# The bias tiles of the first attention: another place, and rounded among the turning units

**Profiler page.** How to read it: one execution, slowest core, us unless ns; L and a number is a source line. 1 busy time by engine, 2 the same in 40 slices (tenths; PEclk the granted TensorE clock), 3 DMA queues, 4 the chain that set the end, 5 groups by cost and what they waited for, 6 DMA issues and landing times. The chain is left out here.

```text
span 777.4 us, 12187 instructions
## 1 busy us (share of the span) xinstructions
PE 715.2 (92%) x4588; PEld 564.2 (73%) x4588; DVE 460.9 (59%) x1158; ACT 310.2 (40%) x637; POOL 227.3 (29%) x251
## 2 busy tenths in 40 slices
PE   3999999998988999999999998988998999999997
PEld 2687786676864776677868677755866888888886
DVE  3157668856447664477841456367747466656665
ACT  4536533116524652565422126433744323141320
POOL 4230005114432001030041143322003547565571
PEclk9968999999999999999999999999999999999999
DMA  9422010100000000210000040000000212222001
GB/s 228 130 57 72 2 59 1 42 1 0 2 1 0 1 2 1 87 44 2 2 1 17 25 153 2 1 1 1 1 1 1 84 68 77 77 77 78 0 1 41
DMA packets 15179, 27.98 MB, mean 36 GB/s; under 512 B 3029, under 2 KB 10470, under 8 KB 14097
## 3 DMA queue, kind: packets, MB, share of 16 engines
q1 hardware_dynamic: 14672, 27.04, 11.2%
q0 software_dynamic: 448, 0.17, 0.1%
HBM read 22.92 MB, written 4.27 MB: 35 GB/s over the span
## 5 line engine op out<-in xcount | busy, mean ns | idle before, releaser
L690 PE MATMUL ps<-ident_r 128*128 128x512 f32 x430 | 148.9, 451 | 5.9 <-DVE slots_k_tok L1732 5.0
L539 POOL TENSOR_TENSOR rstd<-veps,half_neg 128x1 f32<-128x1 f32 x57 | 31.1, 553 | 333.1 <-DVE veps L1570 333.1
L1628 DVE TENSOR_REDUCE neg_max<-ps 98x2 fp32r<-98x392 f32 (+3 forms) x168 | 96.1, 577 | 46.5 <-PE ps L1071 16.9
L1272 ACT ACTIVATE shared_work<-ps 128x512 f32<-128x512 f32 (+2 forms) x144 | 75.9, 531 | 75.6 <-PE ps L869 51.3
L690 PEld LDWEIGHTS ps<-ident_r 128*128 128x128 f32 x430 | 79.2, 202 | 21.9 <-DVE slots_k_tok L1732 7.7
L710 PE MATMUL ps<-yP,w_high 128*128 128x512 f32 x288 | 83.2, 398 | 3.3 <-DVE w_low L1875 2.4
L655 POOL TENSOR_TENSOR h_low<-he,h_high 128x512 fp32r<-128x512 f32 x48 | 61.9, 1293 | 66.3 <-DVE h_high L1907 49.9
L1480 ACT ACTIVATE silu<-ps 128x512 f32<-128x512 f32 x48 | 28.7, 598 | 117.4 <-PE ps L710 117.4
L1903 DVE TENSOR_TENSOR he<-ps,silu 128x512 f32<-128x512 f32 x48 | 33.1, 690 | 58.3 <-ACT silu L1480 44.6
L710 PEld LDWEIGHTS ps<-yP,w_high 128*128 128x128 f32 x288 | 53.5, 190 | 16.4 <-issue 3.8
L710 PE MATMUL ps<-yP,w_low 128*128 128x512 f32 x192 | 59.7, 392 | 0.0
(11 more groups left out here) (276 smaller groups left out, 1441.8 us busy)
## 6 DMA issues: line engine op xcount, KB each, us to landing
e_raw<-in_e_gu SPq DMA_DIRECT2D x8, 1152.0 KB, 5.3
e_down<-in_e_down SPq DMA_DIRECT2D x8, 288.0 KB, 5.7
rel_scratch<-shared_rows SPq DMA_DIRECT2D x8, 248.1 KB
x_in<-in_x SPq DMA_DIRECT2D x3, 480.0 KB, 3.4
w_l_wqkv<-in_l_wqkv SPq DMA_DIRECT2D x3, 432.0 KB
w_l_w<-in_l_w SPq DMA_DIRECT2D x2, 576.0 KB, 5.7
shared_k_tok<-in_f_w SPq DMA_DIRECT2D x2, 576.0 KB, 5.1
shared_rows<-rel_scratch SPq DMA_DIRECT2D x16, 64.3 KB
```

The costliest lines, as they stand in the source:

```text
L539: nc.gpsimd.tensor_tensor(rstd[:, t:t + 1], veps[:, t:t + 1], half_neg[:, t:t + 1], ALU.pow).then_inc(L["rstd"].sem, 1)
L690: mm(ps[:, bank, :], ident_r[:], ident_r[:].unsqueeze(1).to_broadcast([128, 4, 128]), start=True, stop=True)
L1272: nc.scalar.activation(PT[0:rows, u % RING, 0:cols], ps[0:rows, T_BANKS[u % 2], 0:cols], ACT.Exp, scale=-1.0).then_inc(A["ex"].sem, 1)
L1628: last = v.tensor_reduce(neg_max[r, i, 0:n], ps[r, S_BANKS[i % 2], c0:c0 + n * w].rearrange("p (n w) -> p n w", w=w), AX.X, ALU.min)
```

**Starting point.**

| what | value |
|---|---|
| median of 2 runs | 772.94 us |
| the profiled execution, its own time | 779.61 us |
| its span in the profile | 777.4 us |
| mean granted clock of TensorE | 0.98 |
| TensorE products (PE) busy | 715.2 us, 92% |
| VectorE (DVE) busy | 460.9 us, 59% |
| ScalarE (ACT) busy | 310.2 us, 40% |
| GpSimd (POOL) busy | 227.3 us, 29% |

**Computes.**

```python
qkv = xw.reshape(Bw, N, DIM) @ qkv_w + qkv_b
...
q, k, v = (qkv[0], qkv[1], qkv[2])
scale = HEAD ** (-0.5)
attn = jnp.einsum('bqc,bkc->bqk', q * scale, k)
...
rel_h = jnp.einsum('bhwc,hkc->bhwk', r_q, Rh)
rel_w = jnp.einsum('bhwc,wkc->bhwk', r_q, Rw)
attn = attn.reshape(-1, WIN, WIN, WIN, WIN) + rel_h[..., None] + rel_w[..., None, :]
attn = jax.nn.softmax(attn.reshape(-1, N, N), axis=-1)
out = attn @ v
```

**Patch.** The bias tiles 0 and 1 go to the key slots instead of k_tok, so that nothing of the bias lies where units 14 and 15 still read. ScalarE makes the five high parts after its copies of units 7, 9, 11, 13 and 15. The low parts go from VectorE to POOL, between its adds and its part of the second layer norm. TensorE waits for four tiles ahead of unit 16 and for the fifth ahead of unit 22, the filler there goes from 17 products to 1 (beside the one that follows each unit), and the filler before unit 0 goes from 7 products to 10.

```diff
--- before.py
+++ after.py
@@ -211,7 +211,7 @@
 
         def bias_slots(t):
             if t < 4:
-                return k_tok[:, t].rearrange("p h (d e) c -> p h d (e c)", d=2)
+                return (k_slots if t < 2 else k_tok)[:, t].rearrange("p h (d e) c -> p h d (e c)", d=2)
             return place("rows", TILES * BIAS * HEADS, [128, HEADS, 2, BIAS], F32R)
 
 
@@ -563,6 +563,12 @@
                     pool.wait_ge(*ln1["yn"].at(it, t + 1))
                     nc.gpsimd.tensor_tensor(a_tok[:, t], x_in[:, t], l0_bproj[:],
                                             ALU.add).then_inc(xb_ready.sem, 1)
+                for t in range(TILES):
+                    n = rows_of(t)
+                    pool.wait_ge(*b_high.at(it, t + 1))
+                    parts = bias_slots(t)[0:n]
+                    nc.gpsimd.tensor_tensor(parts[:, :, 1], relsel[0:n, t].rearrange("p k h -> p h k"),
+                                            parts[:, :, 0].bitcast(F32), ALU.subtract).then_inc(b_low.sem, 1)
                 ln_pool(it, ln2, TILES)
                 for t in range(TILES):
 
@@ -826,19 +832,17 @@
                           ).then_inc(v_mm.sem, 1)
                 qk_tile(4)
                 pe.wait_ge(*v_ev.at(it, 4))
-                keep_busy(7, 3)
+                keep_busy(10, 3)
                 pe.wait_ge(*qk_hi.at(it, 2 * TILES))
                 pe.wait_ge(*qk_lo.at(it, 4 * TILES))
-                for u in range(16):
-                    slot_unit(u)
-                    keep_busy(1, 3)
-                keep_busy(2, 3)
-                pe.wait_ge(*b_high.at(it, 1))
-                for t in range(TILES):
-                    keep_busy(3, 3)
-                    pe.wait_ge(*b_low.at(it, t + 1))
-                pe.wait_ge(*b_high.at(it, TILES))
-                for u in range(16, 24):
+                for u in range(24):
+                    if u == 16:
+                        keep_busy(1, 3)
+                        pe.wait_ge(*b_high.at(it, 4))
+                        pe.wait_ge(*b_low.at(it, 4))
+                    if u == 22:
+                        pe.wait_ge(*b_high.at(it, TILES))
+                        pe.wait_ge(*b_low.at(it, TILES))
                     slot_unit(u)
                     keep_busy(1, 3)
                 pe.wait_ge(*sl_hi.at(it, 24))
@@ -1327,18 +1331,17 @@
                 act.wait_ge(prep_sel, 4)
                 for t in range(TILES):
                     qk_high(t)
-                for u in range(16):
+                for u in range(24):
                     slot_even(u)
-
-                act.wait_ge(rel_in.sem, (it + 1) * (16 * RELDMAS))
-                act.wait_ge(rest_in[it], 16 * RESTDMAS)
-                act.wait_ge(*rel_mask.at(it, 1))
-                for t in range(TILES):
-                    n = rows_of(t)
-                    nc.scalar.copy(bias_slots(t)[0:n, :, 0], relsel[0:n, t].rearrange("p k h -> p h k")
-                                   ).then_inc(b_high.sem, 1)
-                for u in range(16, 24):
-                    slot_even(u)
+                    if u == 7:
+                        act.wait_ge(rel_in.sem, (it + 1) * (16 * RELDMAS))
+                        act.wait_ge(rest_in[it], 16 * RESTDMAS)
+                        act.wait_ge(*rel_mask.at(it, 1))
+                    if u in (7, 9, 11, 13, 15):
+                        t = (u - 7) // 2
+                        n = rows_of(t)
+                        nc.scalar.copy(bias_slots(t)[0:n, :, 0], relsel[0:n, t].rearrange("p k h -> p h k")
+                                       ).then_inc(b_high.sem, 1)
                 exps(it, a0, groups0, lambda u: (WROWS, 392) if u < 2 * HEADS else (128, 256))
                 evac_T(it, a0["otr"], TILES, a0["oT"])
                 table(ACT.Gelu)
@@ -1665,13 +1668,6 @@
                     values_in(t)
                 qk_low(4)
                 for u in range(24):
-                    if u == 16:
-                        for t in range(TILES):
-                            n = rows_of(t)
-                            dve.wait_ge(*b_high.at(it, t + 1))
-                            parts = bias_slots(t)[0:n]
-                            v.tensor_tensor(parts[:, :, 1], relsel[0:n, t].rearrange("p k h -> p h k"),
-                                            parts[:, :, 0].bitcast(F32), ALU.subtract).then_inc(b_low.sem, 1)
                     dve.wait_ge(*sl_mm.at(it, u + 1))
                     for dst, src in slot_parts(u)[1]:
                         last = v.tensor_copy(dst, src)
```

**After the run.** The kernel now needs 0.52% more time.

The kernel after takes 777.69 us (median of 43 runs, 774.42 to 780.49), the kernel before 772.76 us (median of 42 runs). The ratio is 1.0052 with a 95% interval of 1.0037 to 1.0067: slower by about half a per cent.

What follows compares the result with a forecast made beforehand. TensorE's queue was taken to set the end around the change, with ScalarE pacing the later units. A 5 us gain in both passes, some of the clock's gain and some of its loss were weighed to 767 us, range 759 to 776.

Steps and rivals of the forecast that it cites:

- the bias would start 2.5 us earlier in each pass: Second pass: first bias unit near 347.1 instead of 349.6, 2.5 us earlier; two passes give 5 us.
- The chain behind the number: From unit 7's copy: six units and four high parts on ScalarE take 6.5 us, then POOL's fourth low part 1.0 to 1.3.
- The 5 us for two passes: Ahead of the bias units: the first starts 2.5 us earlier in each pass, so two passes gain 5 us.
- the strongest way to the other side: Before unit 16: the bare wait drops the clock in both passes, about 781 us; no chance of its own given.
- the eight bias units: After a clock drop, each unit takes 1.28 us instead of 0.68, losing 4.8 us each pass.
- several: After a clock drop, the attention starts at half clock for several us more.
- the weighing: Whole kernel: 5 us gain in both passes, some of the clock's gain and some of that loss, giving 767 us.
- the wait that the prediction worked out: Before unit 16: a new wait of about 3 us, with one filler product where 17 stood.
- the 9 us that the first pass might win: Before unit 0: if keep_busy(10) keeps the clock at 1.00, the first pass gains some 9 us instead of 2.5.

**Why the prediction was wrong.**

The forecast was 767 us, faster by 6; the kernel took 777.69 us, slower by 4.9 (ratio 1.0052, 1.0037 to 1.0067). The main cause is the idle wait of 2.5 us that the change leaves in front of the bias units with one filler product where 17 stood: in both passes of the trace TensorE's granted clock falls from 1.00 to 0.50 inside it. With ten more products in that wait and nothing else changed, the clock stays at 1.00 there and the kernel takes 767.18 us, 10.5 us less. That this is the forecast's 767 is no merit of the forecast, which was made for the bare wait.

- That the bias would start 2.5 us earlier in each pass was right: it starts 13.41 us after the first unit instead of 15.92, so 2.51 us. The chain behind the number held too: ScalarE's copies set the pace, with 6.3 us from its copy of unit 7 to the fourth high part (48.33 to 54.64) where 6.5 were worked out, and the fourth low part on POOL, estimated at 1.0 to 1.3 us, took 1.2. The 5 us for two passes are there too once the clock is kept: with ten products ahead of the first unit in both, the new order with its wait filled takes 767.18 us and the old order 772.19.
- That the bare wait might drop the clock was named as the strongest way to the other side, 781 us. It is what happened. Its price was well sized for the eight bias units (4.8 us forecast, 4.42 measured from the first bias unit to the first scores); the attention lost 2.0 us where "several" were said. Together 6.4 us against a gain of 2.5, so a pass is 62.6 us instead of 58.8. The measured 777.69 us lies nearer to that 781 than to the 767 chosen.
- The step that failed is the last one, the weighing: "a gain of 5 us in both passes, some of the clock's gain and some of that loss". Only a part of the loss was counted, and it came whole, in both passes. The trace of the kernel before already had a pass whose clock fell soon after only 0.65 us without a product (its other pass had the same gap and no fall), and the wait that the prediction worked out was about 3 us. With the 17 products taken from the kernel before and nothing of the change in it, the wait is 5.48 us, the clock fell in the same place in both passes of the trace, and of four executions two took 783.5 and 784.9 us and two 799.4 and 799.5; a bare wait alone, without the new order, is enough.
- The other half of that step was the 9 us that the first pass might win by ten products instead of seven ahead of its first unit. The mechanism held as far as the runs tell: in the trace of after the clock stays at 1.00 through those units, and with ten products alone in the kernel before none of ten executions was near 779 us, where seven of 19 without them took 778.4 us or more. But the gain was not there to be had in a typical run. The profile shows an execution of 779.6 us; 32 of the 42 runs took 770.5 to 774.4 us and had no such loss, and with ten products alone the median was 772.19 us against 773.1. The forecast took one execution for the kernel, although the 771.5 and 774.37 us that stood beside it were 5 us or more lower.

From the start of unit 0 to the transposes after the attention, the two passes of after lose 2 x 3.85 = 7.7 us by the traces, and the medians differ by 4.9. Outside these stretches the six traces took 650.4 (the kernel after) to 654.0 us (the kernel before with ten products), with short falls of the clock in other places from one execution to the next; whether the remaining 2 to 3 us belong there was not tried and stays open.

**What to carry to other kernels.**

When a change shortens a wait, look at what filled it: here the filler was worth 6.4 us a pass and the shorter wait only 2.5. Work out the idle time that is left on the engine whose clock can fall, and fill it to its measured length (11 products in 2.5 us here); a wait that ends earlier but stands bare can cost more than a long one that was filled. And before a gain is taken from one profile, compare its own time with the timed runs: a profiled execution well above them shows a loss that most runs don't have.

**What the runs showed of the hardware that was not expected.**

After a fall the clock stayed at 0.50 for long, although the records show TensorE busy again: in after from 55.0 to about 72 in the first pass, with products in all of the time from 58 to 66 (the turning units and their filler) and in 3.51 of the next 4 us. A bare wait of 2.5 us was thus paid for over a stretch several times as long, and a third of the price (2.0 of 6.4 us) fell to the attention, which the change doesn't touch. A fall may also come well behind the idle time: in the first pass of before TensorE had nothing to do from about 43.3 to 43.9, ahead of unit 0, and the clock was still at 1.00 up to 46.5 and fell before 47.0, with units running at their full pace between. And it may come or not: the second pass of that trace has the same 0.65 us (333.04 to 333.69) and no fall. Of 19 executions of before seven took 778.4 us or more, of ten with that gap closed none.

The same holds for a wait of 2.5 us. In front of the bias units the clock fell in all five bare waits that were traced (three of 2.5 us, two of 5.48 us). But five of the traces have another bare wait of that length in the last stage, for a low part made by VectorE. Here it is in the kernel before (first two lines) and in the kernel after with both waits before the bias filled (timeline, and windows of TensorE alone):

```profile
602.90 1.54 PE L710 MATMUL ps<-yP,w_high 128*128 128x512 f32 x3 [2.45 <-DVE w_low L1875]
604.00:606.00 2.00, 2.00 (x7) 0.50 0.79 230
...
592.50 0.94 PE L716 MATMUL ps<-yP,w_high 128*128 128x512 f32 x3 [2.52 <-DVE w_low L1871]
592.00:594.00 2.00, 1.50 (x7) 1.00 0.21 28
594.00:596.00 2.00, 2.00 (x10) 1.00 0.76 281
```

In the traces of before, of after and of before with ten products the clock fell around the end of that wait and was back at 1.00 within 4 us, against 17 us and more behind the bare waits before the bias units. In those of before without its filler and of after with the waits filled it did not fall there at all. What decides between these cases is not shown.
